# Gates r and z formed in turn on the PSUM bank that holds h times U3

**Profile.** One profiled execution on the slowest core, in us unless ns is written; L12 is line 12 of the kernel. 1 busy time (PEld: TensorE's weight loads), 2 busy tenths in 40 slices (PEclk: granted clock), 3 DMA queues, 4 the chain that ended last, 5 costly groups with the idle time before them and its releaser, 6 DMA issues.

```text
span 1494.6 us, 27313 instructions
## 1 busy us (share of the span) xinstructions
PE 1411.4 (94%) x8768; PEld 1194.3 (80%) x8768; DVE 1227.9 (82%) x3824; ACT 1037.6 (69%) x2716; POOL 567.2 (38%) x843
## 2 busy tenths in 40 slices
PE   4677999999999999999999999999999999999985
PEld 4556888888888888888888888888888888878864
DVE  5556898988889898888989888898988888897865
ACT  3464858677685867768596776859677685967643
POOL 2334253433425243342624434262444426242300
PEclk7889999999999999999999999999999999999998
DMA  5010101020110102011010201101020110101000
GB/s 151 15 29 15 29 12 47 1 58 1 30 29 15 43 1 57 1 29 29 15 43 1 58 1 29 29 15 43 1 57 2 29 30 15 30 1 43 1 15 14
DMA packets 41294, 39.90 MB, mean 27 GB/s; under 512 B 3776, under 2 KB 41152, under 8 KB 41152
## 3 DMA queue, kind: packets, MB, share of 16 engines
q1 hardware_dynamic: 41152, 38.16, 10.1%
HBM read 12.98 MB, written 8.39 MB: 14 GB/s over the span
## 4 chain that ended last, share of the span: by engine, by line
PE 86%; DVE 6%; ACT 4%; issue 2%; DMA 1%; POOL 1%; SPq 0%; ACTq 0%; DVEq 0%; POOLq 0%
PE GP L257 8%; PE GP L258 8%; PE GP L259 8%; PE MP L257 6%; PE MP L259 6%; PE MP L258 6%; PE GQ L257 6%; PE GQ L258 6%; PE GQ L259 6%; PE GP L956 5%; PE MP L1055 3%; PE MP L1063 2%; PE CP L257 2%; PE GQ L1127 2%; PE CP L1006 2%
## 5 line engine op out<-in xcount | busy, mean ns | idle before, releaser
L437 POOL TENSOR_TENSOR p<-p,prd 128x512 f32<-128x512 f32 x128 | 133.3, 1042 | 363.1 <-DVE prd L810 363.1
L542 ACT ACTIVATE p<-p,pnm 128x128 f32<-128x128 f32 x512 | 198.7, 396 | 9.7 <-DVE pnm L804 9.7
L257 PE MATMUL GP<-a_lo,w_hi 128*128 128x512 f32 x384 | 157.4, 410 | 0.0
L258 PE MATMUL GP<-a_hi,w_lo 128*128 128x512 f32 x384 | 151.7, 395 | 0.0
L259 PE MATMUL GP<-a_hi,w_hi 128*128 128x512 f32 x384 | 151.6, 395 | 0.0
L609 ACT ACTIVATE hv<-GP,bias_v 128x512 f32<-128x512 f32 x96 | 65.3, 680 | 86.5 <-PE GP L259 86.4
L800 DVE CUSTOM_DVE_ANT_0 p<-MP,mask 128x128 f32<-128x128 f32 x512 | 118.1, 286 | 2.1 <-issue 2.0
L386 POOL TENSOR_TENSOR cln_ve<-cln_mv,eps 128x2 f32<-128x2 f32 x64 | 26.8, 419 | 200.2 <-DVE cln_mv L711 200.2
L542 ACT ACTIVATION_READ_ACCUMULATOR p<-p,pnm 128x1 f32 x512 | 100.0, 195 | 0.0
L257 PE MATMUL CP<-w_lo,c_hi 128*128 128x256 f32 (+1 forms) x256 | 81.2, 317 | 17.6 <-DVE c_lo L730 16.2
L885 DVE TENSOR_TENSOR hv<-hv,ht 128x512 f32<-128x512 f32 x96 | 66.2, 689 | 31.1 <-ACT hv L609 31.1
(11 more groups left out here) (198 smaller groups left out, 4864.5 us busy)
## 6 DMA issues: line engine op xcount, KB each, us to landing
kd_both<-k_both SPq DMA_DIRECT2D x128, 128.0 KB, 2.6
xin<-in_x SPq DMA_DIRECT2D x16, 512.0 KB, 4.2
out<-hv SPq DMA_DIRECT2D x16, 512.0 KB, 2.9
p<-in_w SPq DMA_DIRECT2D x2, 256.0 KB, 4.6
p<-in_wqkv SPq DMA_DIRECT2D x2, 256.0 KB, 6.0
pt<-in_w SPq DMA_DIRECT2D x2, 256.0 KB, 3.3
hu<-in_w SPq DMA_DIRECT2D x2, 256.0 KB, 4.4
rt<-in_w SPq DMA_DIRECT2D x2, 256.0 KB, 5.0
```

The costliest lines, as they stand in the source:

```text
L257: pe.matmul(dst, lhs[0], rhs[1], start=start, stop=False)
L258: pe.matmul(dst, lhs[1], rhs[0], start=False, stop=False)
L437: pool.tensor_tensor(p, p, prd[b % 2][:, block_heads(k_)].unsqueeze(2).to_broadcast((128, HB, N)), ALU.mult).then_inc(sc_norm, 1)
L542: last = act.activation(p[:, h_, :], p[:, h_, :], ACT.Exp, bias=pnm[b % 2][:, h_:h_ + 1], scale=SCALE, accum_out=pden[b % 2][:, h_:h_ + 1])
```

**Timings so far.**

| | before |
|---|---|
| timed runs, median | 1496.27 us |
| the profiled execution's own time | 1496.48 us |
| its span in the trace | 1494.6 us |
| mean granted TensorE clock | 0.979 |
| TensorE matmul busy | 1411.4 us (94%), 8768 instructions |
| TensorE weight load busy | 1194.3 us (80%) |
| VectorE busy | 1227.9 us (82%), 3824 instructions |
| ScalarE busy | 1037.6 us (69%), 2716 instructions |
| GpSimd busy | 567.2 us (38%) |

**Computes.**

```python
for _ in range(T):                                   # T = 3
    a_in = jnp.einsum('nm,bmd->bnd', in_mat, h)      # in_mat = out_mat = adj
    a_out = jnp.einsum('nm,bmd->bnd', out_mat, h)
    av = jnp.concatenate([a_in, a_out], axis=-1)
    z = jax.nn.sigmoid(_lin(av, w3_w, w3_b) + _lin(h, u3_w, u3_b))
    r = jax.nn.sigmoid(_lin(av, w4_w, w4_b) + _lin(h, u3_w, u3_b))
    hv = jnp.tanh(_lin(av, w5_w, w5_b) + _lin(r * h, u5_w, u5_b))
    h = (1.0 - z) * h + z * hv
```

**Change tried.** h times U3 stays in its PSUM bank in GQ. r is formed by accumulating a times W4 onto it, and tanh reads the bank directly. Then a times (W3 - W4) is accumulated onto the same bank, which makes it the sum for z, and tanh reads it a second time. The copy to `hu`, the two sums on VectorE and their semaphores go. W3 - W4 is formed once, ahead of the groups. `res` gets a tile of its own, so the wait for the store moves from the candidate's tanh to the sum of the result. The order lists of the engines are written anew, their starting point in the cycle included.

```diff
 # weights, once
-raw_4 = [raw(hu, 0), raw(hu, 1)]
+raw_4 = [raw(hn, 0), raw(hn, 1)]
+dve.tensor_tensor(raw_3[0], raw_3[0], raw_4[0], ALU.subtract).then_inc(raw_ready, 1)
...
-res = hv[:, :, :, :].rearrange("p k g n -> p (k g n)").rearrange("p (g d) -> p g d", g=G)
+res = sb("res", [128, G, D])
...
 # ScalarE
-def hu_copy(g, n):
-    k_ = n % KB
-    act.wait_ge(hu_mm, step(g, n) + 1)
-    act.activation(hu[:, k_, :, :], feat(GQ)[:, k_, :, :], ACT.Copy).then_inc(hu_copied, 1)
 def r_tanh_part(g, n):
-    act.wait_ge(r_sum, step(g, n) + 1)
-    act.activation(rt[:, k_, :, :], rt[:, k_, :, :], ACT.Tanh, bias=bias_r[:, k_:k_ + 1], scale=0.5).then_inc(r_tanh, 1)
+    act.wait_ge(r_mm, step(g, n) + 1)
+    act.activation(rt[:, k_, :, :], feat(GQ)[:, k_, :, :], ACT.Tanh, bias=bias_r[:, k_:k_ + 1], scale=0.5).then_inc(r_tanh, 1)
 def z_tanh_part(g, n):
-    act.wait_ge(z_sum, step(g, n) + 1)
-    act.activation(zt[:, k_, :, :], zt[:, k_, :, :], ACT.Tanh, bias=bias_z[:, k_:k_ + 1], scale=0.5).then_inc(z_tanh, 1)
+    act.wait_ge(z_mm, step(g, n) + 1)
+    act.activation(zt[:, k_, :, :], feat(GQ)[:, k_, :, :], ACT.Tanh, bias=bias_z[:, k_:k_ + 1], scale=0.5).then_inc(z_tanh, 1)
 def hv_tanh_part(g, n):
-    if n < KB and later(g):
-        act.wait_ge(stored, 16 * g)
...
 # VectorE
-def r_sum_part(g, n):
-    dve.wait_ge(r_mm, step(g, n) + 1)
-    dve.wait_ge(hu_copied, step(g, n) + 1)
-    dve.tensor_tensor(rt[:, k_, :, :], feat(GP)[:, k_, :, :], hu[:, k_, :, :], ALU.add).then_inc(r_sum, 1)
-def z_sum_part(g, n):
-    dve.wait_ge(z_mm, step(g, n) + 1)
-    dve.tensor_tensor(zt[:, k_, :, :], feat(GQ)[:, k_, :, :], hu[:, k_, :, :], ALU.add).then_inc(z_sum, 1)
 def res_sum_part(g):
+    if later(g):
+        dve.wait_ge(stored, 16 * g)
...
 # TensorE
 def hu_part(g, n):
-    features(GQ, o, U3, hhi, hlo).then_inc(hu_mm, 1)
+    features(GQ, o, U3, hhi, hlo, stop=False).then_inc(hu_mm, 1)
 def r(g, n):
-    features(GP, o, W4, ahi, alo).then_inc(r_mm, 1)
+    features(GQ, o, W4, ahi, alo, start=False).then_inc(r_mm, 1)
 def z(g, n):
-    pe.wait_ge(hu_copied, step(g, n) + 1)
     pe.wait_ge(a_lo, step(g, n - o) + KB)
-    features(GQ, o, W3, ahi, alo).then_inc(z_mm, 1)
+    pe.wait_ge(r_tanh, step(g, n) + 1)
+    features(GQ, o, W34, ahi, alo, start=False, again=True).then_inc(z_mm, 1)
 def v5(g, n):
-    pe.wait_ge(r_sum, step(g, n) + 1)
+    pe.wait_ge(a_lo, step(g, n - n % KB) + KB)
     features(GP, n % KB, W5, ahi, alo, stop=False)
 def hn_turn(g, n):
-    pe.wait_ge(z_sum, step(g, n) + 1)
+    pe.wait_ge(z_tanh, step(g, n) + 1)
...
 # part of the order lists (TensorE; the number after + is the group's offset)
-... g_hu.4+0 g_r.4+0 g_hu.5+0 g_r.5+0 g_z.4+0 g_z.5+0 g_v.4+0 g_v.5+0 g_u5.4+0 g_u5.5+0 ...
+... g_hu.4+0 g_hu.5+0 g_r.4+0 g_v.4+0 g_r.5+0 g_z.4+0 g_z.5+0 g_v.5+0 c_out0.0+3 g_u5.4+0 g_u5.5+0 ...
```

More of the change, by code:

```diff
@@ L40 @@
 TENSOR_ORDER = """
[L41 to L45, removed]
@@ L46 @@
-    g_turn.2+0 m_mix.3+1 g_a.4+0 g_turn.3+0 m_proj.0+1 g_a.5+0 m_proj.1+1 c_y.0+3 c_y.1+3 g_hu.4+0 g_r.4+0
-    g_hu.5+0 g_r.5+0 g_z.4+0 g_z.5+0 g_v.4+0 g_v.5+0 g_u5.4+0 g_u5.5+0 c_out0.0+3 m_x3t+1 g_a.0+1 g_a.1+1
-    g_turn.4+0 m_x2t.0+2 m_x2t.1+2 c_out0.1+3 g_turn.5+0 m_k.0+2 m_k.1+2 g_hu.0+1 m_v.0+2 m_v.1+2 m_q.0+2
+    m_turn.6+1 m_turn.7+1 g_u5.3+0 m_mix.3+1 g_z.3+0 g_turn.2+0 m_proj.0+1 m_proj.1+1 c_y.0+3 g_turn.3+0
+    g_a.4+0 c_y.1+3 g_a.5+0 g_hu.4+0 g_hu.5+0 g_r.4+0 g_v.4+0 g_r.5+0 g_z.4+0 g_z.5+0 g_v.5+0 c_out0.0+3
@@ new lines @@
+    g_u5.4+0 g_u5.5+0 m_x3t+1 g_a.0+1 g_a.1+1 g_turn.4+0 m_x2t.0+2 m_x2t.1+2 c_out0.1+3 g_turn.5+0 m_k.0+2
+    m_k.1+2 g_hu.0+1 m_v.0+2 m_v.1+2 g_hu.1+1 m_q.0+2 m_q.1+2 g_r.0+1 g_r.1+1 m_score.0+2 m_score.1+2
+    g_z.0+1 m_score.2+2 g_v.0+1 m_score.3+2 g_v.1+1 c_x1t.0+3 c_x1t.1+3 g_u5.0+1 g_u5.1+1 m_turn.0+2 g_z.1+1
+    m_turn.1+2 c_h.0+3 g_turn.0+1 c_h.1+3 m_mix.0+2 c_h.2+3 g_a.2+1 g_turn.1+1 m_score.4+2 c_h.3+3
+    m_score.5+2 g_hu.2+1 c_s2+3 g_a.3+1 m_turn.2+2 m_turn.3+2 g_hu.3+1 m_mix.1+2 g_r.2+1 m_score.6+2 g_r.3+1
@@ L49 @@
+    m_score.7+2 g_v.3+1 m_turn.4+2 c_et+3 m_turn.5+2 g_z.2+1 c_hp.0+3 m_mix.2+2 c_hp.1+3 g_v.2+1 g_u5.2+1
 """
 SCALAR_ORDER = """
[L51 to L59, removed]
@@ L60 @@
-    g_hucopy.4+1 c_yhi.1+4 c_norm1.0+3 g_rtanh.4+1 g_hucopy.5+1 m_norm0.1+2 g_rtanh.5+1 g_rhi.4+1 g_rhi.5+1
-    g_vtanh.4+1 g_ztanh.4+1 c_norm1.1+3 g_ztanh.5+1
+    c_norm1.1+2 g_vtanh.4+0 g_vtanh.5+0 m_ht+1 m_h0hi+1 g_ahi.0+1 m_x2hi.0+2 m_x2hi.1+2 m_khi.0+2 g_ahi.1+1
+    m_khi.1+2 m_vcopy.0+2 m_vcopy.1+2 m_qhi.0+2 m_qhi.1+2 g_rtanh.0+1 g_norm+0 g_rtanh.1+1 g_rhi.0+1
+    c_norm0.0+3 m_exp.0+2 c_norm0.1+3 g_rhi.1+1 g_ztanh.0+1 m_exp.1+2 c_x1hi.0+3 g_vtanh.0+1 c_x1hi.1+3
+    m_exp.2+2 m_ptcopy.0+2 g_vtanh.1+1 g_ztanh.1+1 m_ptcopy.1+2 c_hcopy.0+3 c_hcopy.1+3 g_hncopy.0+1
@@ new lines @@
+    g_hhi.0+1 m_ohi.0+2 g_hhi.1+1 g_ahi.2+1 c_hcopy.2+3 m_exp.3+2 g_hncopy.1+1 c_hcopy.3+3 m_exp.4+2
+    g_ahi.3+1 m_ptcopy.2+2 m_ptcopy.3+2 m_ohi.1+2 c_exp+3 g_rtanh.2+1 m_exp.5+2 g_rtanh.3+1 g_rhi.2+1
+    m_exp.6+2 c_etcopy+3 m_ptcopy.4+2 m_ptcopy.5+2 g_rhi.3+1 m_exp.7+2 m_ohi.2+2 c_eluexp.0+3 c_eluexp.1+3
+    g_vtanh.2+1 m_ptcopy.6+2 m_ptcopy.7+2 g_ztanh.2+1 m_ohi.3+2 g_vtanh.3+1 g_ztanh.3+1 g_hncopy.2+1
+    g_hhi.2+1 g_hhi.3+1 g_hncopy.3+1 g_ahi.4+1 c_yhi.0+4 g_ahi.5+1 c_yhi.1+4 m_norm0.0+2 g_rtanh.4+1
@@ L62 @@
+    m_norm0.1+2 g_rhi.4+1 c_norm1.0+3 g_rtanh.5+1 g_ztanh.4+1 g_rhi.5+1 g_ztanh.5+1
 """
 VECTOR_ORDER = """
[L64 to L72, removed]
@@ L73 @@
-    m_klo.0+3 m_klo.1+3 g_stats+1 g_alo.0+2 c_x1sum.0+4 c_stats.0+4 g_alo.1+2 c_x1sum.1+4 m_qlo.0+3
-    m_qlo.1+3 g_rsum.0+2
+    m_olo.3+1 g_update.3+0 m_obias.0+1 g_hlo.2+0 c_stats.2+2 m_obias.1+1 g_hlo.3+0 m_stats.0+1 m_stats.1+1
+    g_alo.4+0 g_alo.5+0 c_stats.3+2 c_ylo.0+3 m_x3sum.0+1 g_rh.4+0 m_stats.2+1 m_x3sum.1+1 g_rh.5+0
+    m_stats.3+1 c_ylo.1+3 g_rlo.4+0 g_rlo.5+0 m_norm1.0+1 m_norm1.1+1 g_update.4+0 g_update.5+0 m_x2lo.0+2
+    m_x2lo.1+2 m_h0lo+1 g_res+0 g_alo.0+1 m_klo.0+2 m_klo.1+2 g_alo.1+1 g_stats+0 c_x1sum.0+3 c_stats.0+3
@@ new lines @@
+    m_qlo.0+2 m_qlo.1+2 g_rh.0+1 c_x1sum.1+3 m_max.0+2 g_rh.1+1 c_stats.1+3 m_max.1+2 m_prd.0+2 m_max.2+2
+    g_rlo.0+1 g_rlo.1+1 m_max.3+2 m_prd.1+2 c_x1lo.0+3 c_x1lo.1+3 g_update.0+1 g_update.1+1 m_olo.0+2
+    g_hlo.0+1 m_prd.2+2 g_hlo.1+1 m_max.4+2 m_prd.3+2 g_alo.2+1 m_max.5+2 c_scores+3 g_alo.3+1 m_prd.4+2
+    m_olo.1+2 g_rh.2+1 c_erd+3 m_max.6+2 m_prd.5+2 m_max.7+2 g_rlo.2+1 g_rh.3+1 m_prd.6+2 g_rlo.3+1
+    c_eluin.0+3 m_prd.7+2 m_olo.2+2 c_eluin.1+3 c_eluout.0+3 c_eluout.1+3 g_update.2+1
@@ L75 @@
 """
 POOL_ORDER = """
-    m_pnorm.1+1 m_pnorm.2+1 m_pnorm.3+1 m_pnorm.4+1 m_pnorm.5+1 c_enorm+2 m_pnorm.6+1 m_pnorm.7+1 c_rstd.2+2
-    m_residual.0+1 m_rstd.0+1 m_residual.1+1 m_rstd.1+1 m_gamma.0+1 m_gamma.1+1 m_rstd.2+1 c_rstd.3+2
-    m_rstd.3+1 m_keep+1 c_xb+3 m_x2b+2 c_rstd.0+3 g_rstd+0 c_rstd.1+3 m_pnorm.0+2
+    c_enorm+2 m_pnorm.5+1 m_pnorm.6+1 m_pnorm.7+1 m_residual.0+1 c_rstd.2+2 m_residual.1+1 m_rstd.0+1
+    m_rstd.1+1 m_gamma.0+1 m_gamma.1+1 c_rstd.3+2 m_rstd.2+1 m_rstd.3+1 m_keep+1 c_xb+3 g_rstd+0 m_x2b+2
@@ L80 @@
+    c_rstd.0+3 c_rstd.1+3 m_pnorm.0+2 m_pnorm.1+2 m_pnorm.2+2 m_pnorm.3+2 m_pnorm.4+2
 """
-SYNC_ORDER = "m_spread.1+2 c_load+4 m_spread.0+3 g_store+1"
+SYNC_ORDER = "m_spread.1+1 m_spread.0+2 c_load+4 g_store+0"
 AHEAD = 4
@@ L102, in gnn_stack @@
         W0, WQ, WK, WV, WP = (pair(n, [128, KB, D]) for n in ("w0", "wq", "wk", "wv", "wp"))
-        W3, W4, W5, U3, U5 = (pair(n, [128, KB, D]) for n in ("w3", "w4", "w5", "u3", "u5"))
+        W34, W4, W5, U3, U5 = (pair(n, [128, KB, D]) for n in ("w34", "w4", "w5", "u3", "u5"))
         W1 = pair("w1", [128, KB, D + 2])
@@ L152, in gnn_stack @@
         ahi, alo = pair("a", [128, KB, G, N])
-        hu = sb("hu", [128, KB, G, N])
         rt = sb("rt", [128, KB, G, N])
@@ L219, in gnn_stack @@
         a_mm, a_hi, a_lo = sem("a_mm"), sem("a_hi"), sem("a_lo")
-        hu_mm, hu_copied = sem("hu_mm"), sem("hu_copied")
-        r_mm, r_sum, r_tanh, rh_done, rh_hi, rh_lo = (sem(n) for n in ("r_mm", "r_sum", "r_tanh", "rh_done", "rh_hi", "rh_lo"))
-        z_mm, z_sum, z_tanh = sem("z_mm"), sem("z_sum"), sem("z_tanh")
+        hu_mm = sem("hu_mm")
+        r_mm, r_tanh, rh_done, rh_hi, rh_lo = (sem(n) for n in ("r_mm", "r_tanh", "rh_done", "rh_hi", "rh_lo"))
+        z_mm, z_tanh = sem("z_mm"), sem("z_tanh")
         hv_mm, hv_tanh, hv_diff, hv_scaled, h_new = (sem(n) for n in ("hv_mm", "hv_tanh", "hv_diff", "hv_scaled", "h_new"))
@@ L253, in inner, with three @@
             return KB * (T - 1) * g + n
[L255 to L259, removed]
+        def three(pe, dst, lhs, rhs, start, stop, again=False):
+            pe.matmul(dst, lhs[0], rhs[1], start=start, stop=False, skip_group_check=again)
+            pe.matmul(dst, lhs[1], rhs[0], start=False, stop=False, skip_group_check=again)
+            return pe.matmul(dst, lhs[0], rhs[0], start=False, stop=stop, skip_group_check=again)
```

(19 more changed lines are left out.)

**After the run.** Change in run time: -1.1%.

| | before | after |
|---|---|---|
| timed runs, median | 1495.58 us (1494.07 to 1497.87, 4 runs) | 1479.12 us (1477.93 to 1481.44, 4 runs) |
| ratio | | 0.9891 (95% interval 0.9871 to 0.9910) |
| span of the profiled execution | 1494.6 us | 1476.0 us |

What follows compares the result with a forecast made beforehand. The prediction took TensorE to bound the kernel. It added 2 to 4 us in the middle and about 3.9 us at the end, 6 to 8 at best, and took 6: 1496.3 - 6 = 1490 us, range 1480 to 1501, 8 times in 10.

Steps and rivals of the forecast that it cites:

- TensorE bounds the kernel, and lighter helpers can shorten little in the middle: Middle of the run: TensorE hardly waits for the gates, nearly all removed work was hidden; perhaps 2 to 4 us gained.
- The end: Last group: r's and z's sums leave the chain, 1.3 us for each step, about 3.9 us in three steps.
- The tanh from PSUM costs no more: r's and z's tanh, now reading PSUM, should cost no more than the candidate's tanh, which takes 680 ns.
- The way to a slower kernel: TensorE waiting 0.3 us for r's tanh in 48 places: 14 us, less 4, giving 1506 us; chance of slower 0.20.

**Why the prediction was wrong.**

The direction was right, the size was not: 16.5 us were won by the medians, where 6 were forecast and 16 would have been the edge of the range. And the direction was right partly by luck, since what the forecast took for the cause, the work taken away, gave nothing by itself. The main cause of the gain is the order lists that were rewritten with it; the removed work made room for them. Two measurements show it. The changed dataflow under the old lists took 1499.95 us, 0.3% more than before (1495.29 us), though 129 us of VectorE's and 56 us of ScalarE's work were gone. And the changed kernel with one piece of TensorE's list moved back (u5, the product with U5, of the fourth half step, the second half of the second step, ahead of the last two attention transposes; no work changed) took 1494.74 us against 1494.65 before: none of the gain was left. This second run says that the place counts, not that it is the only one: in the middle it cost 11.5 us where the change had won 6.4, and about 3 us of its loss at the end were a lower TensorE clock.

Point by point, with both traces cut into a start (up to the first attention transpose of group 1), a middle (13 groups) and an end:

- *TensorE bounds the kernel, and lighter helpers can shorten little in the middle, 2 to 4 us from the few waits.* TensorE was the bound, but the term was taken too small, and for the wrong reason. In the whole middle there was one wait, 0.44 us in each of 13 groups, 5.8 us together: attention's mix (probabilities times v) waited for ScalarE's copies of the transposes ahead of it. It went wholly, and the time of a group fell from 86.77 to 86.28 us, 6.4 us over 13 groups. What ended that wait was not a gate, a sum or the copy of h times U3, and with these gone under the old lists it still stood there (5.7 us). The new list removes it by putting u5's six matmuls into the gap. With u5 put back ahead the group takes 87.16 us.
- *The start.* The forecast had no term for it. It became 6.1 us shorter (attention of group 1 reaches its first transpose at 150.2 us instead of 156.3). This is the step that failed worst: the diff rewrote five order lists, and the forecast did not cost them at all. The old dataflow under the new lists starts at 150.5 us, the new dataflow under the old lists at 154.9 us. One cause in the lists was isolated: the kernel before with u5 moved, whose start was 158.1 us, starts 3.2 us earlier when the fourth attention score is also put ahead of the transposes of x1.
- *The end, 0.70 + 0.61 us for the two sums in each of three steps, 3.9 us.* The end became 6.1 us shorter, but hardly by this. With the changed dataflow under the old lists the three steps of the last group took 20.2, 20.1 and 29.2 us, against 21.5, 20.9 and 29.3 before, and of the first difference about 1.5 us are a lower TensorE clock in the execution before. What is left for the shorter chain is about 0.8 us, in the second step. The third step won nothing: TensorE works there from the product with U3 to the last product with U5 without a gap, before (from 1465.27 to 1479.80 us) as after, so the sums were hidden behind its own matmuls. The lines that the forecast read are those of the second step. Of the 6.1 us, 1.5 are the clock, 1.9 lie between the first attention transposes of the last two groups (84.9 us apart before, 83.0 after; 84.9 with the dataflow alone), and about 2 more in the last group's first step, which the dataflow alone did not shorten either. These came with the lists; which of their places gave how much was not separated.
- *The tanh from PSUM costs no more.* Right: 678 and 687 ns, where they took 721 and 716 from SBUF.
- *The way to a slower kernel, z waiting for r's tanh behind other work in ScalarE's queue.* The new lists avoid it, but the mechanism is real. With the 96 copies put back on ScalarE as mere load, TensorE waits there 2.2 us a group, and the kernel takes 1514.99 us.

Why could the kernel before not simply have had the better place? With u5 moved in the old kernel, together with the tanh behind it, the wait at the mix went, and TensorE waited instead for the new h (8.2 us in 13 groups) and for a copy of the other half's h (3.3 us): 1506.84 us, 0.8% slower. In the changed kernel the mix, z, a turn of the other half, both projections and a product of the first stage stand between u5 and that turn of h. Conversely the new lists cannot carry the old work: with the sums alone put back as load on VectorE the changed kernel took 1515.87 us, with sums and copies 1555.00 us. So lists and dataflow go together, and neither brought time by itself. What stays open is whether some other list, made for the old dataflow, would have reached the same time. The one tried, with the old pieces put in by hand, took 1601.06 us, which says little about the best one. Not tried alone either was the own tile of `res`, which the diff brings along.

**What to carry to other kernels.**

In this kernel each engine runs a list in fixed order and one engine is busy 99% of the middle; taking work from the other engines was not worth its duration there, only the order that became possible. Before costing such a change, list the busiest engine's remaining waits and ask of each whether the diff touches the piece that ends it, and read a rewritten order as a change in its own right, the start and the end included. A wait that goes when one piece is moved can come back a few pieces later, so a single place has to be tried inside the kernel that it was made for. And before a microsecond or two of a trace is put down to the code, compare the granted clock of both stretches.

**What the runs showed of the hardware.**

A VectorE operation with two SBUF inputs can wait for GpSimd. r times h (`rt<-rt,ht`, 128x512) took 690 ns in the mean after. Under the old lists with the changed dataflow it took 827 ns in the mean: 12 of the 96 began 0.03 to 0.04 us behind GpSimd's multiplication by gamma and took 1.80 us, and none of the others took more than 0.72. That kernel, VectorE:

```profile
285.12 1.80 DVE L852 SCALAR_TENSOR_TENSOR rt<-rt,ht 128x512 f32<-128x512 f32 x1
```

and GpSimd, in the same microseconds:

```profile
285.09 2.99 POOL L445 TENSOR_TENSOR on<-on,gamma_s 128x512 f32<-128x512 f32 x2
```

The Trainium skill, page "SBUF — State Buffer", section "Who interferes with whom", says that a VectorE instruction with two SBUF inputs contends with a GpSimd instruction that reads SBUF. The trace agrees: 1.80 us beside one, at most 0.69 us for the 38 that ran beside no GpSimd operation. So a removed wait let an operation start earlier and run into another engine's work. Whether this is part of why the removal alone brought nothing was not separated; VectorE's busy time fell by 90 us there (from 1227.9 to 1137.7), where 129 us of sums were gone.

The granted clock of TensorE changes what a stretch costs. Two 128x512 matmuls of the last group, before, in one run of products and 4 us apart, the first at 1.2 GHz and the second at 2.4:

```profile
1424.14 0.63 PE L257 MATMUL GQ<-h_lo,u_hi 128*128 128x512 f32 x1
1428.16 0.39 PE L258 MATMUL GP<-a_hi,w_lo 128*128 128x512 f32 x1
```

From the start of one matmul to the next it was 0.43 us at the lower level and 0.23 at the higher.
